# GNN stack on one core: a third of the one-hot columns of a histogram made by POOL during the sort

## The chip, the cores and the metric

The kernel runs on one core of one Trainium2 chip. The metric is the device time of one execution in microseconds (us); the kernel before takes 7943.63 us, the median of three runs.

## The reference

Four graph layers over 100,000 nodes of 64 features and 50,000 edges are applied one after the other, each followed by a residual sum and a layer norm. Every one of them gathers rows of the nodes by `src`, makes a message for each edge and sums the messages by `dst`:

```python
    x = _layernorm(x + _L0_gnn_ref(x, src, dst, edge_type_8, ...), axis=-1)
    x = _layernorm(x + _L1_gnn_ref(x, src, dst, edge_attr_8, ...), axis=-1)
    x = _layernorm(x + _L2_gnn_ref(x, edge_weight, src, dst, ...), axis=-1)
    x = _layernorm(x + _L3_gnn_ref(x, L3_gnn_W, edge_weight, src, dst, edge_type_8), axis=-1)
...
def _segment_sum(src, seg, n):
    return jax.ops.segment_sum(src, seg, n)
```

Only the first 400 us or so of the kernel matter here, in which the edges are sorted by `dst` and the nodes that have any edge are counted and numbered.

## The kernel before

**Preparation.** The edges lie as 128 partitions x 391 columns (`TE` = 391, `T` = 392 with padding). VectorE sorts 65,536 words (a code of `dst` with the edge's number) in two buffers `Wd[0]` and `Wd[1]` of 128 x 512 with a bitonic network: 36 steps within blocks (lines 879 to 889), 9 steps (891, 892), and seven merges (894 to 907), each with two turns through TensorE: VectorE raises `sort_ready`, TensorE transposes four blocks into a bank and raises `sort_turned`, VectorE copies the bank back. A step is one call of `link`: two or four `tensor_tensor` (minimum and maximum), each with both inputs in SBUF, then a wait for their own semaphore `step`.

**The histogram.** The kernel also needs, for each of the 100,000 nodes, whether an edge ends there. TensorE counts that as a sum of outer products over the 391 columns of edges: for column `c_`, VectorE's `mark_column` (lines 814 to 820) compares a row of numbers `iotaH` (float16) with the column's two digits `hotA` and `hotB` (float32, one for each partition) and writes a one-hot tile of 256 and 392 bfloat16 elements into one of eight buffers `hot` (they lie in `attr`). TensorE's `count_to` (lines 1811 to 1818) waits for `hot_made`, multiplies the two halves of 128 with the 392 and adds them up in banks 2 and 3, and raises `hot_used`, for which `mark_column` waits before it writes a buffer again.

**Their order.** `link(..., columns=HOTS)` puts two columns behind the instructions of each sort step, ahead of the wait for the step. The list `hot_ahead` holds how many columns exist at each of the 14 turns, so that TensorE counts just so many ahead of a turn. There are 136 sort steps, so 272 columns are made in the sort, and the other 119 at line 934 (`columns=TE`), after the sort.

**What follows.** Line 933 raises `idx_ready` when the sorted order is known. Two chains leave from there:

- POOL, which has been waiting for it at line 703, issues 392 gathers (line 706) that bring the sorted edges' payload from memory.
- VectorE makes the remaining 119 columns (line 934), waits for `hot_used` (937), numbers the nodes (938 to 969), finds runs of equal `dst` and more (971 to 1046), raises `setup_done`, and goes with the other engines through the pass N1: 98 groups of 1024 nodes, which make the first dense product of all nodes.

They join at the pass R1: VectorE waits for the payload (line 1160), puts fields together and raises `src_ready` (1175); POOL waits for that (line 709) and starts R1's gathers. Fourteen passes follow in order, each after the one before.

Of the kernel before, what the change touches and what calls it, by code (L numbers as in the profile page):

```python
# [9 lines left out]
BF16 = mybir.dt.bfloat16  # L10
F16 = mybir.dt.float16
ALU = mybir.AluOpType
# [3 lines left out]
P = 128  # L16
# [14 lines left out]
def build(nc, a, out):  # L31
# [4 lines left out]
    TE = -(-E // P)  # L36
# [19 lines left out]
    with ctx:  # L56
        def sb(name, shape, dt=F32):
            return ctx.enter_context(nc.sbuf_tensor(name, shape, dt))[tuple(slice(None) for _ in shape)]
# [85 lines left out]
        S = [sb(f"S{s}", [P, G, P]) for s in range(2)]  # L144
        ST = [sb(f"ST{s}", [P, W]) for s in range(2)]
# [42 lines left out]
        HB = G * Q  # L188
        attr_flat, coef3_flat = (t.rearrange("p t b -> p (t b)") for t in (attr, coef3))
        hot = [attr_flat[:, s * 324:(s + 1) * 324].bitcast(BF16) for s in range(8)]  # L190
        iotaH = attr_flat[:, 2592:2592 + HB // 2].bitcast(F16)
        hotA, hotB = srcF[:, 0:TE], ndst[:, 0:TE]
        work = [coef3_flat[:, s * 8 * Q:(s + 1) * 8 * Q] for s in range(4)]
# [39 lines left out]
        bank = [ctx.enter_context(nc.psum_tensor(f"bank{s}", [P, W], F32))[:, :] for s in range(4)]  # L233
# [15 lines left out]
        def sem(name):  # L249
            return ctx.enter_context(nc.semaphore(name))  # L250

        class Count:

            def __init__(self, name, start):
# [7 lines left out]
            pe=["turned", "more_turned", "z_made", "z2_made", "z3_made", "d_made", "termed", "agg_made",  # L262
                "pa_made", "pb_made", "expanded", "hid_made", "hs_made", "proj_made", "c_made", "v_made",
                "rows_made", "fix_made"],
# [3 lines left out]
            dve=["csrc_made", "u_taken", "picked", "marked", "leaky", "leaky2", "leaky3", "d_biased", "weighed",  # L268
                 "halved", "quartered", "reduced", "msg_made", "s_made", "sq_summed", "sq_summed2", "inverted",
                 "inverted2", "normed", "normed2", "s2_made", "same_made", "hs_taken", "scaled", "n_s_made",  # L270
                 "n_sq_summed", "n_inverted", "n_normed",
                 "x3_made", "counted", "slots_put"])
# [137 lines left out]
        lrow_turned = sem("lrow_turned")  # L410
        lrow_made = sem("lrow_made")
        hot_made = sem("hot_made")
        hot_used = sem("hot_used")
        redirected = sem("redirected")
        masks_made = sem("masks_made")
# [69 lines left out]
        MADE = 21  # L485

        HOTS = 2
        hot_ahead, steps_done = [], 36 + 9
        for k in MERGES:
            for more in (k - 9, 9):  # L490
                hot_ahead.append(min(TE, HOTS * steps_done))
                steps_done += more
        hot_ahead.append(min(TE, HOTS * steps_done))
        block = ctx.enter_context(nc.Block())

        @block.sync
# [177 lines left out]
        def _(pool):  # L674
            gp = nc.gpsimd
# [24 lines left out]
                    ).then_inc(made, 1)  # L700


            pool.wait_ge(idx_ready, 1)
            pool.wait_ge(pay_out, 16)
            for t in range(T):
# [5 lines left out]
            for i, q in enumerate(passes):  # L711
# [31 lines left out]
                elif kind == "P":  # L743
                    pool.wait_ge(tgt_ready, 1)
                    for n in range(Q + 5):
# [4 lines left out]
                        if m >= 0:  # L750
                            after("sums_made", m + 1)
                            if m:
                                last = rings["added"][(m - 1) % 4]
# [42 lines left out]
        def _(dve):  # L796
# [5 lines left out]
            hots = [0]  # L802

            def link(*instructions, columns=0):

                for ins in instructions:
                    done[0] += 1
                    ins.then_inc(step, 1)
                for c_ in range(hots[0], min(TE, hots[0] + columns)):
                    mark_column(c_)  # L810
                hots[0] = min(TE, hots[0] + columns)
                dve.wait_ge(step, done[0])

            def mark_column(c_):
                if c_ >= len(hot):
                    dve.wait_ge(hot_used, c_ - len(hot) + 1)
                at = hot[c_ % len(hot)]
                vec.tensor_scalar(at[:, 0:2 * P], iotaH[:, 0:2 * P], hotA[:, c_:c_ + 1], None, ALU.is_equal)
                vec.tensor_scalar(at[:, 2 * P:2 * P + HB], iotaH, hotB[:, c_:c_ + 1], None, ALU.is_equal
                                  ).then_inc(hot_made, 1)  # L820

            link(vec.memset(hI[:, :], PADRAW), vec.memset(Wd[0], PADWORD))
            dve.sem_inc(padded, 1)
            link(vec.memset(big[:, off:off + (3 + R) * TE], 0.0), *[vec.memset(w[:, :], 0.0) for w in
                                                                   (BDl1, BDl2C, ppw, *piw1, *wna, *wes, *wed, *wnb)],
                 vec.memset(zero, 0.0), vec.memset(wet_at, 0.0), *[vec.memset(w[:, :], 1.0) for w in wrw])
# [27 lines left out]
                 vec.tensor_scalar(bI[3], dst_in, 3, None, ALU.bitwise_and))  # L854
            link(vec.tensor_tensor(bI[3], bI[3], bI[2], ALU.bitwise_or), vec.tensor_copy(hotA, bI[0]))
            link(vec.tensor_copy(hotB, bI[3]))


            pI = bits[:, 7:8]
# [10 lines left out]
            at = 0  # L870

            def stage(at, j):
                x = [w.rearrange("p (b t s) -> p b t s", t=2, s=1 << j) for w in Wd]
                lo, hi = x[at][:, :, 0, :], x[at][:, :, 1, :]
                link(vec.tensor_tensor(x[1 - at][:, :, 0, :], lo, hi, ALU.min),
                     vec.tensor_tensor(x[1 - at][:, :, 1, :], lo, hi, ALU.max), columns=HOTS)
                return 1 - at

            for k in range(1, 9):
                for j in range(k - 1, -1, -1):  # L880
                    x = [w.rearrange("p (c r b t s) -> p c r b t s", r=2, t=2, s=1 << j, b=1 << (k - 1 - j))
                         for w in Wd]
                    ins = []
                    for r in range(2):
                        lo, hi = x[at][:, :, r, :, 0, :], x[at][:, :, r, :, 1, :]
                        ins.append(vec.tensor_tensor(x[1 - at][:, :, r, :, r, :], lo, hi, ALU.min))
                        ins.append(vec.tensor_tensor(x[1 - at][:, :, r, :, 1 - r, :], lo, hi, ALU.max))
                    link(*ins, columns=HOTS)
                    at = 1 - at
            link(vec.tensor_scalar(Wd[at], Wd[at], sgn[:, 0:1], None, ALU.mult))  # L890
            for j in range(8, -1, -1):
                at = stage(at, j)
            turns = 0
            for k in MERGES:
# [5 lines left out]
                for j in range(k - 10, -1, -1):  # L900
                    at = stage(at, j)
# [4 lines left out]
                for j in range(8, -1, -1):  # L906
                    at = stage(at, j)
# [13 lines left out]
            ddB, hB, first, new = part[0], part[1], part[2], part[3]  # L921
# [128 lines left out]
            for i, q in enumerate(passes):  # L1050
# [180 lines left out]
                elif kind == "R2":  # L1231
# [41 lines left out]
                    t = Q * G - G + pad - 1  # L1273
# [529 lines left out]
        def _(pe):  # L1803
            te = nc.tensor
# [3 lines left out]
            i64 = ident[0:D, 0:D]  # L1808
            counted = [0]

            def count_to(n):
                for c_ in range(counted[0], n):
                    pe.wait_ge(hot_made, c_ + 1)
                    for h in range(2):
                        ins = te.matmul(bank[2 + h][:, 0:HB], hot[c_ % len(hot)][:, h * P:(h + 1) * P],
                                        hot[c_ % len(hot)][:, 2 * P:2 * P + HB], start=c_ == 0, stop=c_ == TE - 1)
                    ins.then_inc(hot_used, 1)
                counted[0] = max(counted[0], n)


# [1 line left out]
            at = 1  # L1822
            for k in range(1, 9):
                at = (at + k) % 2
            at = (at + 1 + 9) % 2
            for k in MERGES:
                for hops in (k - 9, 9):
# [3 lines left out]
                    for b in range(G):  # L1831
                        ins = te.transpose(bank[turns % 2][:, b * P:(b + 1) * P], Wd[at][:, b * P:(b + 1) * P], ident[:, :])
                    ins.then_inc(sort_turned, 1)
                    at = (at + hops) % 2
            count_to(hot_ahead[turns])
            pe.wait_ge(codes_ready, 1)
            for j, t in enumerate((ddA, hA)):
                for b in range(G):
                    ins = te.transpose(bank[j][:, b * P:(b + 1) * P], t[:, b * P:(b + 1) * P], ident[:, :])
            ins.then_inc(sort_turned, 1)  # L1840
            count_to(TE)

            pe.wait_ge(idx_ready, 1)
            for j in range(2):
                t = part[j]
                te.matmul(bank[6 + j][:, 0:T], shift, t, start=True, stop=False)
                ins = te.matmul(bank[6 + j][:, 1:T], wrap, t[:, 0:T - 1], start=False, stop=True)
# [12 lines left out]
            for k in range(G):  # L1860
                ins = te.transpose(bank[1][0:Q, k * P:(k + 1) * P], part[5][:, k * Q:(k + 1) * Q], ident[:, :])
            ins.then_inc(local_made, 1)
            pe.wait_ge(lrow_made, 1)
            for k in range(G):
                ins = te.transpose(bank[2][:, k * Q:(k + 1) * Q], Wd[1][0:Q, k * P:(k + 1) * P], ident[0:Q, 0:Q])
            ins.then_inc(lrow_turned, 1)
            pe.wait_ge(lcol_ready, 1)
            for k in range(G):
                te.matmul(bank[5][0:Q, k:k + 1], lcol.rearrange("q (g k) -> q k g", k=G)[:, k, :], ident[:, P - 1:P],
                          start=True, stop=True)  # L1870
# [5 lines left out]
            for k in range(G):  # L1876
                ins = te.transpose(bank[0][0:Q, k * P:(k + 1) * P], part[6][:, k * Q:(k + 1) * Q], ident[:, :])
# [4 lines left out]
            for j, w in enumerate(turn_in):  # L1882
                for l in range(3):
                    at = (j % 2 * 3 + l) * D
                    te.transpose(bank[2 + j // 2][:, at:at + D], w[l], i64)
            pe.wait_ge(wet_ready, 1)
            for l in range(3):
                for k in range(G):
                    at = l % 2 * G * D + k * D
                    te.matmul(bank[4 + l // 2][0:G + 1, at:at + D], wet_at[:, l, k, :], i64, start=True, stop=True)  # L1890
            for b in range(R):
                ins = te.transpose(bank[6][0:D, b * D:(b + 1) * D], piw2.rearrange("f (c b) -> f b c", b=R)[:, b, :], i64)
            ins.then_inc(w_turned, 1)
            pe.wait_ge(w_moved, 3)
            for h in range(2):
                for b in range(R):
                    ins = te.matmul(bank[7][h * D:(h + 1) * D, b * D:(b + 1) * D], piw2t[:, b, :], iiw,
                                    start=True, stop=True)
# [3 lines left out]
            for i, q in enumerate(passes):  # L1902
# [85 lines left out]
                elif kind == "R1":  # L1988
                    pe.wait_ge(fields_ready, 1)
                    for j, t in enumerate((srcF, wgt)):  # L1990
                        for k in range(G):
                            ins = te.transpose(bank[2 + j][0:Q, k * P:(k + 1) * P], t[:, k * Q:(k + 1) * Q], ident[:, :])
# [263 lines left out]
                elif kind == "fix":  # L2256
# [3 lines left out]
                    for x in range(2 * G):  # L2260
                        for k in range(G):
                            for s in range(2):
                                ins = te.matmul(bank[0][0:Q, x * D:(x + 1) * D], masks[0:Q, k, s, x, :], LF[:, s, k, :],
                                                start=k == 0 and s == 0, stop=k == G - 1 and s == 1)
# [27 lines left out]
```

## Time and profile before

| | |
|---|---|
| Median of three runs | 7943.63 us (7932.5 to 7958.56) |
| The profiled execution's own time | 7924.67 us |
| Its span, first to last instruction | 7922.9 us |
| Busy: PE, DVE, ACT, POOL | 76%, 62%, 31%, 64% of the span |
| Mean granted clock of TensorE | 0.852 |

PE is TensorE (PEld its weight loads), DVE is VectorE, ACT is ScalarE, POOL is GpSimd, SP the engine that issues most transfers; a q behind a name is that engine's own queue of waits and issues. All times of the trace are in us from the span's start.

### The profile page before, as it was taken

How to read it: one execution, taken by the hardware profiler on the slowest of the kernel's cores; microseconds unless marked ns; L12 is line 12 of the kernel's file. 1: busy time of each engine (PE TensorE's matmuls, PEld its weight loads, DVE VectorE, ACT ScalarE, POOL GpSimd, SP SyncE). 2: the span in 40 equal slices, each digit the busy share in tenths (PEclk: the TensorE clock that was granted, in tenths of full speed). 3: DMA queues.
4: the chain of work that ended last, by engine and by line, in shares of the span. 5: the costliest groups of instructions: out<-in, count | busy, mean ns of one | idle time of the engine just before them, and what ended most of it. 6: DMA issues, size and time to landing. Idle time of an engine off the chain costs nothing. (4 is left out here: it accounts for less than half of the span.)

```text
span 7922.9 us, 130568 instructions
## 1 busy us (share of the span) xinstructions
PE 6009.7 (76%) x32320; PEld 4002.8 (51%) x32320; DVE 4929.2 (62%) x10236; ACT 2467.9 (31%) x5341; POOL 5063.3 (64%) x4778
## 2 busy tenths in 40 slices
PE   5666588677666888888677777779978997988544
PEld 1244466555554433433355555556766675555433
DVE  9855766666664766666577777723423335999444
ACT  0044211011111555555354545422222221222232
POOL 0477277677775788888776666445545554555577
PEclk9799755688887999999898889889989998999555
DMA  4055333355554556555565555458858786555343
GB/s 162 15 165 168 96 74 76 74 115 113 118 114 93 111 107 109 109 104 107 95 161 158 151 157 151 147 117 180 185 135 174 177 180 122 145 146 139 101 126 105
DMA packets 780727, 1006.83 MB, mean 127 GB/s; under 512 B 198210, under 2 KB 410306, under 8 KB 780318
## 3 DMA queue, kind: packets, MB, share of 16 engines
q1 hardware_dynamic: 577322, 829.04, 32.6%
q0 software_dynamic: 195936, 147.78, 20.0%
q10 hardware_dynamic: 7316, 28.33, 0.9%
q8 instruction: 52, 0.85, 0.0%
q14 instruction: 101, 0.83, 0.0%
HBM read 640.09 MB, written 364.49 MB: 127 GB/s over the span
## 5 line engine op out<-in xcount | busy, mean ns | idle before, releaser
L722 POOL DMA_INDIRECT Z<-A,csrcI x1960 | 1966.4, 1003 | 1043.3 <-PE bank L1957 515.0
L756 POOL DMA_INDIRECT A<-sums,tgtI x392 | 642.5, 1639 | 145.5 <-issue 117.6
L706 POOL DMA_INDIRECT big<-pay,hI x392 | 390.4, 996 | 397.9 <-DVEq L933 268.4
L722 POOL DMA_INDIRECT Z<-A,srcI x392 | 424.9, 1084 | 252.2 <-DVE sR L1350 151.5
L1957 PEld LDWEIGHTS bank<-ident,Z 128*128 128x128 f32 x3136 | 461.4, 211 | 230.2 <-issue 230.2
L722 POOL DMA_INDIRECT aux<-XC,srcI x392 | 398.4, 1016 | 243.1 <-issue 105.4
L1955 PE MATMUL bank<-cin,wna 128*128 128x512 f32 x588 | 350.6, 681 | 187.8 <-DMA Z<-A,csrcI 59.9
L722 POOL DMA_INDIRECT Z<-A,UI x392 | 407.8, 1040 | 119.5 <-issue 119.5
L1092 DVE TENSOR_TENSOR aux<-wide,coef 128x512 f32<-128x512 f32 x392 | 252.2, 685 | 371.9 <-PE wide L1935 370.9
L775 POOL DMA_INDIRECT out_x<-sums,dstI x391 | 389.6, 996 | 132.1 <-issue 118.9
L722 POOL DMA_INDIRECT big<-in_x,UI x392 | 387.7, 989 | 119.4 <-issue 119.4
L2079 PE MATMUL bank<-big,msg 128*64 128x512 f32 x784 | 385.6, 638 | 97.1 <-ACT msg L1662 97.1
L1957 PE MATMUL bank<-ident,Z 128*128 128x128 f32 x3136 | 453.7, 292 | 0.0
L1590 ACT COPY sums<-bank 128x256 f32<-128x256 f32 x686 | 253.9, 370 | 583.4 <-DMA out_x<-sums,dstI 289.9
L1585 ACT ACTIVATE tmp<-bank,bns 128x512 f32<-128x512 f32 x294 | 202.1, 688 | 703.6 <-PE bank L1957 703.6
L1076 DVE TENSOR_TENSOR S<-iotaF,lcol 128x512 f32<-128x512 f32 x588 | 402.7, 685 | 12.2 <-issue 8.7
L1342 DVE SCALAR_TENSOR_TENSOR aux<-wide,bn,coef 128x512 f32<-128x512 f32 x294 | 220.6, 750 | 278.6 <-ACT coef L1733 93.5
L1101 DVE TENSOR_TENSOR aux<-aux 128x512 f32<-128x512 f32 (+1 forms) x392 | 376.5, 960 | 12.1
L2251 PE MATMUL bank<-msg,ST 128*128 128x64 f32 x784 | 191.7, 426 | 214.6 <-ACT sums L1590 208.3
L1428 DVE TENSOR_TENSOR msg<-wide,pre 128x256 f32<-128x256 f32 x196 | 83.2, 425 | 430.7 <-ACT pre L1753 430.7
L1965 PE MATMUL bank<-BDC,cin 128*128 128x128 f32 x1568 | 312.6, 281 | 34.9 <-DVE ht L1133 33.8
L2131 PE MATMUL wide<-aux,ST 128*128 128x64 f32 x2352 | 318.8, 279 | 0.3 <-DVE ST L1083 0.3
(406 smaller groups left out, 14817.3 us busy)
## 6 DMA issues: line engine op xcount, KB each, us to landing
rows<-lrow SPq DMA_DIRECT2D x392, 256.0 KB
A<-sums SPq DMA_DIRECT2D x588, 128.0 KB, 3.4
Z<-A SPq DMA_DIRECT2D x588, 128.0 KB
Z<-A,csrcI POOLq DMA_INDIRECT x1960
XC<-big SPq DMA_DIRECT2D x97, 260.0 KB, 2.0
A<-coef ACTq DMA_DIRECT2D x1, 25088.0 KB
X1s<-hout SPq DMA_DIRECT2D x98, 256.0 KB
rows<-srow SPq DMA_DIRECT2D x98, 256.0 KB
```

The lines of the kernel that those rows point to most:

```text
L706: pool.indirect_dma_start(out=pg[:, t, :, :].rearrange("p e f -> p (e f)"), out_offset=None, in_=pay[:, :], in_offset=bass.IndirectOffsetO ...
L722: pool.indirect_dma_start(out=dst(k), out_offset=None, in_=table, in_offset=bass.IndirectOffsetOnAxis(ap=index[:, n * G + k:n * G + k + 1] ...
L756: pool.indirect_dma_start(out=A3[:, :], out_offset=bass.IndirectOffsetOnAxis(ap=tgtI[:, m * G + k:m * G + k + 1], axis=0), in_=sums[m % 4] ...
L775: pool.indirect_dma_start(out=out[:, :], out_offset=bass.IndirectOffsetOnAxis(ap=dstI[0:m, n * G + k:n * G + k + 1], axis=0), in_=sums[n % ...
L1076: sig(vec.tensor_tensor(S[g.r % 2][:, :, :], bc_k(iotaF[:, :], G), lcol[:, cols(g)].unsqueeze(2).to_broadcast([P, G, P]), ALU.is_equal), " ...
L1101: sig(vec.tensor_tensor(y, x[:, :, 0, :], x[:, :, 1, :], ALU.add), "halved")
L1590: sig(sc.copy(flat(sums[g.r]), ps), "sums_made")
L1955: te.matmul(ps, mat[:, :], x, start=True, stop=False)
L1957: ins = te.matmul(col(ps, k), col(Z[g.r].rearrange("p h k d -> p (h k d)"), k), ident[:, :], start=False, stop=k == G - 1)
L1965: te.matmul(col(ps, k), col(x, k), BDC[:, :], start=True, stop=False)
L2079: ins = te.matmul(bank[0][0:D, :], msg[old.r % 2][:, k, :], same[old.r % 2][:, k, :], start=k == 0, stop=k == G - 1)
L2131: ins = te.matmul(hid[:, k * D:(k + 1) * D], col(ST[m.r % 2], k), HS[m.r % 2][:, k, :], start=False, stop=k == G - 1)
```

## The change

POOL makes 130 of the 391 columns (`POOLS = TE // 3`), ahead of its wait for `idx_ready`; VectorE makes the other 261 (`OWN`), two behind each sort step as before until they are used up. POOL has four buffers of its own (`pool_hot`, in `S` and `ST`, which the sort doesn't use). A new semaphore `hot_ready` tells POOL that the digits are there. TensorE counts a column of POOL's after each second one of VectorE's; the two helpers `used_of_own` and `used_of_pool` turn a column's number into the count of `hot_used` at which its buffer is free.

```diff
+        pool_hot = [t[:, 0:324].bitcast(BF16) for t in (*(x.rearrange("p g w -> p (g w)") for x in S), *ST)]
...
+        POOLS = TE // 3
+        OWN = TE - POOLS
+        assert OWN >= 2 * POOLS
+
+        def used_of_own(c_):
+
+            return c_ + 1 + min(POOLS, c_ // 2)
+
+        def used_of_pool(c_):
+            return 3 * (c_ + 1)
...
-                hot_ahead.append(min(TE, HOTS * steps_done))
+                hot_ahead.append(min(OWN, HOTS * steps_done))
...
+            pool.wait_ge(hot_ready, 1)
+            for c_ in range(POOLS):
+                if c_ >= len(pool_hot):
+                    pool.wait_ge(hot_used, used_of_pool(c_ - len(pool_hot)))
+                at = pool_hot[c_ % len(pool_hot)]
+                gp.tensor_scalar(at[:, 0:2 * P], iotaH[:, 0:2 * P], hotA[:, OWN + c_:OWN + c_ + 1], None, ALU.is_equal)
+                gp.tensor_scalar(at[:, 2 * P:2 * P + HB], iotaH, hotB[:, OWN + c_:OWN + c_ + 1], None, ALU.is_equal
+                                 ).then_inc(pool_hot_made, 1)
...
             pool.wait_ge(idx_ready, 1)
...
-                for c_ in range(hots[0], min(TE, hots[0] + columns)):
+                for c_ in range(hots[0], min(OWN, hots[0] + columns)):
...
-                    dve.wait_ge(hot_used, c_ - len(hot) + 1)
+                    dve.wait_ge(hot_used, used_of_own(c_ - len(hot)))
...
             link(vec.tensor_copy(hotB, bI[3]))
+            dve.sem_inc(hot_ready, 1)
...
+            def count_in(hot_, c_, first, last):
+                for h in range(2):
+                    ins = te.matmul(bank[2 + h][:, 0:HB], hot_[c_ % len(hot_)][:, h * P:(h + 1) * P],
+                                    hot_[c_ % len(hot_)][:, 2 * P:2 * P + HB], start=first, stop=last)
+                ins.then_inc(hot_used, 1)
+
             def count_to(n):
                 for c_ in range(counted[0], n):
                     pe.wait_ge(hot_made, c_ + 1)
...
+                    count_in(hot, c_, c_ == 0, c_ == OWN - 1)
+                    if c_ % 2 == 1 and c_ // 2 < POOLS:
+                        pe.wait_ge(pool_hot_made, c_ // 2 + 1)
+                        count_in(pool_hot, c_ // 2, False, False)
                 counted[0] = max(counted[0], n)
...
-            count_to(TE)
+            count_to(OWN)
```

## Rows read from the trace of the kernel before

**Rows 1.** Waits up to 450 us, and around R1's start: engine, line, waited for, total, times, longest.
```profile
POOL big L706 <- DVEq L933: 268.4, 1, 268.4
PEld bank L1815 <- DVE attr L819: 224.0, 370, 3.5
...
POOL aux L722 <- DVEq L1175: 99.0, 1, 99.0
```

**Rows 2.** Busy time of each engine by stretch of time.
```profile
core 0: us, PE busy (x) PEld busy (x) DVE busy (x) ACT busy (x) POOL busy (x), PEclk, DMA share, GB/s
48.00:268.00 220.00, 139.35 (x546) 40.25 (x544) 203.98 (x802) 7.89 (x10) 0.00 (x0) 0.87 0.36 142
268.00:390.00 122.00, 80.41 (x382) 36.48 (x382) 96.07 (x346) 9.21 (x34) 91.95 (x79) 0.75 0.10 19
540.00:690.00 150.00, 104.43 (x659) 74.56 (x658) 87.22 (x180) 73.81 (x150) 111.31 (x117) 1.00 0.52 167
690.00:840.00 150.00, 104.64 (x656) 74.33 (x655) 87.30 (x180) 73.45 (x150) 76.43 (x81) 1.00 0.50 164
```

**Rows 3.** Timeline at the join of the two chains: start, us, engine, line, operation, [idle before].
```profile
793.28 0.94 POOL L706 DMA_INDIRECT big<-pay,hI  x1 [0.31 <-issue]
...
883.61 0.69 DVE L1116 TENSOR_TENSOR hout<-sR,rs 128x512 f32<-128x512 f32 x1
886.95 1.13 DVE L1161 TENSOR_TENSOR aux<-big,dstB 128x392 f32<-128x392 f32 x1 [2.65 <-DMA X1s<-hout]
...
892.49 0.36 DVE L1174 CAST srcI<-srcF 128x392 int32<-128x392 f32 x1
...
893.18 1.69 POOL L722 DMA_INDIRECT aux<-XC,srcI  x1 [98.95 <-DVEq L1175]
```

**Rows 4.** VectorE's timeline from the end of the sort to N1.
```profile
274.07 0.36 DVE L934 TENSOR_SCALAR dstB<-aux 128x392 f32<-128x392 f32 x1
274.35 0.28 DVE L818 TENSOR_SCALAR attr<-attr,srcF 128x256 bf16<-128x256 f16 x1
...
324.97 0.31 DVE L819 TENSOR_SCALAR attr<-attr,ndst 128x392 bf16<-128x392 f16 x1
325.95 1.04 DVE L939 COPY coef<-bank 128x392 f32<-128x392 f32 x2 [0.67 <-PE bank L1815]
...
384.97 0.17 DVE L1151 COPY big<-coef 128x8 f32<-128x8 f32 x1 [11.10 <-ACT fold L1545]
```

**Rows 5.** VectorE's groups up to 268.6 us.
```profile
L819 DVE TENSOR_SCALAR attr<-attr,ndst 128x392 bf16<-128x392 f16 x272 | 85.1, 313 | 0.0
L818 DVE TENSOR_SCALAR attr<-attr,srcF 128x256 bf16<-128x256 f16 x272 | 75.3, 277 | 0.0
L875 DVE TENSOR_TENSOR aux<-aux 128x256 f32<-128x256 f32 x100 | 41.6, 416 | 0.5
...
L886 DVE TENSOR_TENSOR aux<-aux 128x128 f32<-128x128 f32 x72 | 20.6, 287 | 0.0
```

**Rows 6.** VectorE's groups from 270 to 340 us.
```profile
L819 DVE TENSOR_SCALAR attr<-attr,ndst 128x392 bf16<-128x392 f16 x119 | 36.8, 309 | 0.0
L818 DVE TENSOR_SCALAR attr<-attr,srcF 128x256 bf16<-128x256 f16 x119 | 33.3, 280 | 0.0
```

**Rows 7.** One sort step with its two columns on VectorE, and the next step's start.
```profile
265.61 0.41 DVE L875 TENSOR_TENSOR aux<-aux 128x256 f32<-128x256 f32 x1
265.95 0.41 DVE L876 TENSOR_TENSOR aux<-aux 128x256 f32<-128x256 f32 x1
266.28 0.27 DVE L818 TENSOR_SCALAR attr<-attr,srcF 128x256 bf16<-128x256 f16 x1
266.48 0.31 DVE L819 TENSOR_SCALAR attr<-attr,ndst 128x392 bf16<-128x392 f16 x1
266.71 0.27 DVE L818 TENSOR_SCALAR attr<-attr,srcF 128x256 bf16<-128x256 f16 x1
266.90 0.31 DVE L819 TENSOR_SCALAR attr<-attr,ndst 128x392 bf16<-128x392 f16 x1
267.14 0.41 DVE L875 TENSOR_TENSOR aux<-aux 128x256 f32<-128x256 f32 x1
```

**Rows 8.** POOL's groups of the whole span: its instructions that read or write SBUF themselves.
```profile
L696 POOL IOTA spare<- 128x392 int32 x1 | 1.3, 1255 | 0.0
...
L734 POOL TENSOR_SCALAR_AFFINE_SELECT big<-big 128x512 f32<-128x512 f32 x1 | 0.6, 612 | 0.1
...
L682 POOL TENSOR_SCALAR_AFFINE_SELECT ident<-ident 128x128 f32<-128x128 f32 x1 | 0.3, 285 | 0.2 <-POOL notfirst L679 0.2
```

**Rows 9.** Line 706's gathers alone in two stretches: busy (x), clock, DMA share, GB/s.
```profile
274.00:325.00 51.00, 41.89 (x30) 0.94 0.06 8
400.00:500.00 100.00, 72.93 (x77) 1.00 0.52 166
```

**Rows 10.** Line 1215, a small copy within SBUF, over all of R1.
```profile
L1215 DVE CAST csrcI<-aux x98: 154/170/458, 941.9 to 1442.1; 128x4 f32 x88, 128x4 int32<-128x4 f32 x10
```

**Rows 11.** TensorE's timeline around a turn of the sort.
```profile
96.81 0.94 PE L1815 MATMUL bank<-attr 128*128 128x392 bf16 x4 [0.59 <-DVE attr L819]
...
107.76 5.71 PE L1815 MATMUL bank<-attr 128*128 128x392 bf16 x16 [2.01 <-DVE attr L819]
113.86 0.93 PE L1815 MATMUL bank<-attr 128*128 128x392 bf16 x4 [0.39 <-DVE attr L819]
```

More of the change, by code:

```diff
@@ L412, in build @@
         hot_made = sem("hot_made")
+        hot_ready = sem("hot_ready")
+        pool_hot_made = sem("pool_hot_made")
         hot_used = sem("hot_used")
@@ L490, in build @@
             for more in (k - 9, 9):
-                hot_ahead.append(min(TE, HOTS * steps_done))
+                hot_ahead.append(min(OWN, HOTS * steps_done))
                 steps_done += more
-        hot_ahead.append(min(TE, HOTS * steps_done))
+        hot_ahead.append(min(OWN, HOTS * steps_done))
         block = ctx.enter_context(nc.Block())
@@ L808, in link @@
                     ins.then_inc(step, 1)
-                for c_ in range(hots[0], min(TE, hots[0] + columns)):
+                for c_ in range(hots[0], min(OWN, hots[0] + columns)):
                     mark_column(c_)
-                hots[0] = min(TE, hots[0] + columns)
+                hots[0] = min(OWN, hots[0] + columns)
                 dve.wait_ge(step, done[0])
@@ L1813, in count_to @@
                     pe.wait_ge(hot_made, c_ + 1)
[L1814 to L1817, printed above, removed]
+                    count_in(hot, c_, c_ == 0, c_ == OWN - 1)
+                    if c_ % 2 == 1 and c_ // 2 < POOLS:
+                        pe.wait_ge(pool_hot_made, c_ // 2 + 1)
+                        count_in(pool_hot, c_ // 2, False, False)
                 counted[0] = max(counted[0], n)
```

## The prediction

> **What bounds the kernel now.** The change touches only what lies before R1, so the page's shares of the whole span say little; I asked which wait ends last there. The view of waits shows POOL idle for 268 us until line 933 (the sorted order is known), and again for 99 us until line 1175, which starts R1 [rows 1]. Two chains lead from line 933 to that point, and the timeline at their join tells which is later [rows 3]: POOL's last payload gather ends at 794.2, N1's last VectorE instruction at 884.3, and line 1161 starts 2.65 us behind it, released by N1's last store. So the payload has been there for some 90 us, and what sets R1's start, and with it all passes behind, is VectorE's chain: sort, leftover columns, numbering, N1. Within it VectorE is busy for 204 of 220 us of the sort, while POOL does nothing and TensorE mostly waits for columns [rows 1, 2]. Behind the sort VectorE runs without a gap from the first leftover column at 274.35 to the last at 324.97, and line 939 starts at 325.95 [rows 4]. N1 keeps its pace with or without gathers beside it: 659 matmuls in 540 to 690, with 117 gathers, and 656 in 690 to 840, with 81 [rows 2]. Whatever VectorE gains or loses before N1 therefore reaches the end of the kernel whole.
>
> **What is removed.** Of 391 columns 272 lie in the sort and 119 behind it [rows 5, 6]; afterwards all 261 of VectorE's fit into the sort (two for each of 136 steps). A column costs VectorE not its two durations (0.28 and 0.31 us, they overlap) but the distance of two columns: 266.28 to 266.71, 0.43 us [rows 7]; over the leftover ones 324.97 + 0.31 − 274.35 = 50.9 us for 119, 0.428 each [rows 4].
>
> - Behind the sort: line 939 can follow line 934 at about 274.5 instead of 325.95: 51.4 us.
> - In the sort: 272 − 261 = 11 columns, 4.7 us.
>
> Together 56.1 us off VectorE's chain, if nothing is put in their place. `hot_ready` is an increment on VectorE's queue, counted as nothing (a tenth of a us at most).
>
> **What is added on POOL.** 130 columns of two `tensor_scalar`, of 256 and 392 elements. The trace has no such instruction on POOL. The nearest one that reads and writes SBUF is the affine select: 285 ns for 128 elements, 612 for 512, that is 0.85 ns for an element above 176 fixed [rows 8]. That gives 394 + 510 = 0.90 us a column, 117 us for all, of which 0.55 us a column (72 us) is elements. POOL's longest instruction of such a size is an iota of 392 elements with 1.26 us [rows 8]; by that rate a column would be 2.1 us. POOL has from about 23 us to the end of the sort, 1.6 us or more for each column, and the step on VectorE takes 1.53 us (265.61 to 267.14) [rows 7]. By the affine select POOL keeps pace; by the iota it doesn't.
>
> **What that costs VectorE.** If the two engines could work in SBUF side by side, nothing. The trace says that they get in each other's way. Line 706's gathers come every 100 / 77 = 1.30 us beside N1, but every 51 / 30 = 1.70 us while VectorE makes columns back to back [rows 9]: POOL loses 0.40 us at each. In the other direction line 1215, a copy of four elements, takes 170 ns in the middle and up to 458 beside POOL's work [rows 10]. Against it: columns take as long beside gathers as without them, 309 and 313 ns [rows 5, 6]. But a gather's own work in SBUF is a few indices and descriptors; a column is 648 elements. I take it that each of POOL's instructions keeps VectorE's out for the time in which it works on elements, at the least, and for all its duration at the most: 72 to 117 us over the 130 columns, and 95 in the middle. VectorE has an instruction ready at nearly any moment, so there is no idle time to absorb it; only its 16 idle us in 220 [rows 2], in the turns, could.
>
> The page "SBUF — State Buffer" of the Trainium skill, section "Who interferes with whom", has a rule for this: VectorE shares one pair of SBUF ports with GpSimd; a VectorE instruction in a two-port mode (a 16-bit `tensor_scalar` can be one), or one with two SBUF inputs against a GpSimd instruction that reads SBUF, excludes the other for its whole length. The columns are of the first kind, the sort's minima and maxima of the second, so by the page the whole sort is exposed; it speaks against this change. The slowed gathers [rows 9] agree; no row shows the size in VectorE's direction. With the rule the balance is the forecast below, without it the gain of the first rival.
>
> **TensorE.** It gets six matmuls a step instead of four. At 2.4 GHz four take 0.93 us, so six some 1.4, under 1.53; at 1.2 GHz, granted for a few us after a turn, 16 take 5.71, so six 2.14 [rows 11]. In such a stretch of 6 us it falls behind by about one step, and the eight buffers hold four steps; it has caught up at the next turn. Cost: nothing to 1 us at each of 14 turns, taken as nothing. It would be up to 136 x 0.61 = 83 us if the clock stayed low throughout, against which the rows around 97 and 114 speak.
>
> **Waits added.** POOL's column loop stands ahead of its wait for line 933, with 392 gathers queued behind. It cannot be late by itself: TensorE needs POOL's column 130 before the last transposes, so `idx_ready` comes after it anyhow. The gathers start 4.7 us earlier and 95 later, and lose their 30 slow steps (30 x 0.4 = 12 us): they end near 794.2 − 4.7 + 95 − 12 = 873, and N1 at 884.3 − 56 + 95 = 923. Both shift with the same 95, so N1 stays last by 50 us whatever that number is; the payload is no new wait. SP's and ScalarE's work between 270 and 390 hangs on VectorE and moves with it.
>
> **Sum.** −51.4 − 4.7 + 95 = +39 us. On the profiled execution's 7924.67 us (span 7922.9 and 1.8 around it) that is 7964; its median of runs lies 19 us higher, 7943.63, so the forecast is 7983.
>
> **Rivals.**
>
> - *Side by side* (the other sign). POOL's instructions delay VectorE not at all or by up to 15 us: −56 to −41, about 7892. For it: columns unharmed beside gathers [rows 5, 6]. Place: the 136 steps of the sort; it decides below 56 / 130 = 0.43 us lost for each of POOL's columns.
> - *Only the columns collide, not the minima and maxima.* Columns are 0.86 of a step's 1.53 us [rows 7], 56%: 0.56 x 95 = 53 us lost, net −3, 7941. What is slowed in the trace is slowed beside columns; no row shows minima beside POOL.
> - *POOL is slower than the affine select.* At 1.3 to 2.1 us a column VectorE loses 130 to 190 us, or waits for POOL through `hot_used`: +75 to +130, about 8045. For it: the iota [rows 8].
>
> The page "GPSIMD Engine Reference" of the Trainium skill, section "Elementwise — side-by-side cycle accounting", gives 1.8 cycles an element at 1.2 GHz as the best of a simple loop; estimated from that, a column has 0.97 us of elements and the sum would be −56 + 126 = +70, between forecast and third rival. No row shows it.
>
> **Chances.** The forecast's case (+16 to +61) 0.45; side by side 0.22; only columns 0.18; POOL slower 0.15. Within 0.3% is 24 us, about what a measurement can tell here: 7920 to 7967. Faster takes the first rival and 0.04 of the second: 0.26. Same takes 0.12 of the second and the low end of the forecast's case, 0.09: 0.21. Slower gets the rest, 0.53. The range reaches down to side by side, 7890, and up to POOL's slower case without its far end, 8050; the forecast's own is 7960 to 8005.
>
> **What would show it.** VectorE's line of 392 elements with 261 instructions and none behind the sort; POOL with 130 + 130 `tensor_scalar` of some 0.4 and 0.5 us. Right: a sort step of about 2.2 us instead of 1.53 (idle ahead of VectorE's instructions, or longer ones), the first gather near 365 instead of 274, line 939's counterpart right behind, R1's first gather near 932 instead of 893. A step still near 1.55 us would prove the first rival; VectorE waiting for `hot_used` the third; the wait for the payload ending behind N1 would break my claim on the join. I would be wrong first in VectorE's loss for each of POOL's columns.

## The result and the profile after

The change makes the kernel slower by half a per cent: 7989.39 us (median of 8 runs, 7972.33 to 8012.91) against 7952.44 us before (8 runs beside them, 7932.5 to 7982.22), a ratio of 1.0046 with a 95% interval from 1.0029 to 1.0063. The forecast was +39 us; it is +37 between the medians.

The timeline of the kernel after shows the places that the prediction named: the end of the sort, the payload's first and last gather, N1's last VectorE instruction, R1's first gather.

```profile
359.17 0.36 DVE L960 TENSOR_SCALAR dstB<-aux 128x392 f32<-128x392 f32 x1
359.37 1.24 POOL L731 DMA_INDIRECT big<-pay,hI  x1 [12.09 <-DVEq L959]
...
865.14 0.94 POOL L731 DMA_INDIRECT big<-pay,hI  x1 [0.30 <-issue]
918.76 0.69 DVE L1142 TENSOR_TENSOR hout<-sR,rs 128x512 f32<-128x512 f32 x1
...
928.33 1.69 POOL L747 DMA_INDIRECT aux<-XC,srcI  x1 [62.25 <-DVEq L1201]
```

The sort ends 85.1 us later (359.17 against 274.07 [rows 4]). Behind it nothing is left to count, so the copy that was line 939 starts at 359.57, 33.6 later, and N1's last instruction and R1's first gather are both 35.15 later [rows 3]. The payload's last gather ends at 866.1, 53 us before N1 does: N1 stayed last. So 35 us arise ahead of R1. The profiled span is 50.0 us longer (7972.9 against 7922.9); the other 15 are spread over what follows, and single runs of this kernel differ by up to 40.

The groups of the first 500 us (as rows 5: count, then busy us and mean ns) say where the sort's time went:

```profile
L844 DVE TENSOR_SCALAR attr<-attr,ndst 128x392 bf16<-128x392 f16 x261 | 108.8, 417 | 0.0
L843 DVE TENSOR_SCALAR attr<-attr,srcF 128x256 bf16<-128x256 f16 x261 | 106.4, 407 | 0.0
L724 POOL TENSOR_SCALAR S<-attr,ndst 128x392 bf16<-128x392 f16 x66 | 95.8, 1451 | 0.0
L723 POOL TENSOR_SCALAR S<-attr,srcF 128x256 bf16<-128x256 f16 x66 | 72.8, 1103 | 17.2 <-DVEq L882 17.2
L902 DVE TENSOR_TENSOR aux<-aux 128x256 f32<-128x256 f32 x100 | 51.3, 513 | 0.0
L901 DVE TENSOR_TENSOR aux<-aux 128x256 f32<-128x256 f32 x100 | 42.1, 421 | 0.6
...
L913 DVE TENSOR_TENSOR aux<-aux 128x128 f32<-128x128 f32 x72 | 31.3, 434 | 0.0
L912 DVE TENSOR_TENSOR aux<-aux 128x128 f32<-128x128 f32 x72 | 20.6, 286 | 0.0
```

The columns are longer (313 to 417 ns and 277 to 407 [rows 5]), and so are the maxima, lines 902 and 913: 415 to 513 and 287 to 434. The minima, lines 901 and 912, are as they were (421 against 416, 286 against 287 [rows 5]). Over both sets of buffers POOL's records add up to 2.53 us for a column; they overlap a little, and its 130 columns from 23.12 to 347.28 us are 2.49 each, where I had taken 0.90.

The stretch of rows 2, moved to POOL's time, shows POOL without a pause. The view of waits shows two waits of VectorE for TensorE at the turns, of 15.3 and 14.0 us, that were 9.9 and 5.6 before, with a third of 0.7 that is now 1.5. It also shows TensorE waiting 18 times for a column of POOL's, 19.2 us in all:

```profile
48.00:345.00 297.00, 189.19 (x775) 63.95 (x774) 267.20 (x795) 7.89 (x10) 297.00 (x239) 0.87 0.27 105
```

```profile
DVE aux L925 <- PE bank L1864: 15.3, 7, 3.1
DVE aux L931 <- PE bank L1864: 14.0, 7, 2.5
PE bank L1839 <- POOL S L724: 10.6, 10, 1.4
PE bank L1839 <- POOL ST L724: 8.6, 8, 1.4
```

There is no wait of VectorE for `hot_used`. But TensorE counts POOL's columns ahead of each turn, so a late one delays the turn: two of TensorE's waits for POOL end at 284.72 and 322.47 us, and the waits of VectorE that end just behind them, at 285.70 and 323.45, are its longest, 3.05 us each. Most of the lost time lies inside VectorE's instructions. One sort step in the timeline (start, us, engine, line), with the two POOL instructions that fall into it:

```profile
43.27 0.28 DVE L912 TENSOR_TENSOR aux<-aux 128x128 f32<-128x128 f32 x1
43.47 0.28 DVE L913 TENSOR_TENSOR aux<-aux 128x128 f32<-128x128 f32 x1
43.58 1.45 POOL L724 TENSOR_SCALAR S<-attr,ndst 128x392 bf16<-128x392 f16 x1
43.67 0.28 DVE L912 TENSOR_TENSOR aux<-aux 128x128 f32<-128x128 f32 x1
43.87 0.59 DVE L913 TENSOR_TENSOR aux<-aux 128x128 f32<-128x128 f32 x1
44.39 0.27 DVE L843 TENSOR_SCALAR attr<-attr,srcF 128x256 bf16<-128x256 f16 x1
44.59 0.55 DVE L844 TENSOR_SCALAR attr<-attr,ndst 128x392 bf16<-128x392 f16 x1
45.01 1.03 POOL L723 TENSOR_SCALAR S<-attr,srcF 128x256 bf16<-128x256 f16 x1
45.06 0.49 DVE L843 TENSOR_SCALAR attr<-attr,srcF 128x256 bf16<-128x256 f16 x1
45.48 0.31 DVE L844 TENSOR_SCALAR attr<-attr,ndst 128x392 bf16<-128x392 f16 x1
45.71 0.28 DVE L912 TENSOR_TENSOR aux<-aux 128x128 f32<-128x128 f32 x1
```

The step, from one line 912 at 43.27 to the next at 45.71, takes 2.44 us; before it took 1.66 here. Three VectorE instructions are 0.2 to 0.3 us longer than their like (0.59, 0.55 and 0.49 instead of 0.28, 0.31 and 0.28), together 0.76 of the 0.78 that the step lost, and the others are as short as before although POOL is in the middle of an instruction.

### The profile page after: what moved, and what is told of

It reads as the page before. It is cut to its first block and busy times, and to the rows that moved or that the text cites. A ratio compares the mean times of both kernels' runs of the same rounds, so it can differ in the third digit from the quotient of the medians.

```text
span 7972.9 us, 130569 instructions
## 1 busy us (share of the span) xinstructions
PE 6007.9 (75%) x32320; PEld 3999.4 (50%) x32320; DVE 4950.4 (62%) x9976; ACT 2463.2 (31%) x5341; POOL 5368.6 (67%) x5038
## 5 line engine op out<-in xcount | busy, mean ns | idle before, releaser
L1102 DVE TENSOR_TENSOR S<-iotaF,lcol 128x512 f32<-128x512 f32 x588 | 403.3, 686 | 17.0 <-issue 15.3
```

Of the source, the lines that this page charges most:

```text
L1102: sig(vec.tensor_tensor(S[g.r % 2][:, :, :], bc_k(iotaF[:, :], G), lcol[:, cols(g)].unsqueeze(2).to_broadcast([P, G, P]), ALU.is_equal), " ...
```

## The experiments

Two theories were on record. P: POOL's access to SBUF holds VectorE out, so much for each of its columns, whether anybody waits for them or not. W: VectorE waits because POOL's column comes too late. All runs are compared with the kernel before on the same chip; its medians were 7911.27, 7916.77, 7946.47 or 7952.44 us, so only ratios and shifts are compared across them. Later theories, on which instructions collide and by what the loss goes, stand with their runs. "The sort's end" is the counterpart of line 934 (274.07 before).

**1. POOL does the same instructions, and nobody reads them.** The kernel before, with 130 pairs added:

```diff
+            pool.wait_ge(hot_ready, 1)
+            for c_ in range(TE // 3):
...
+                gp.tensor_scalar(at[:, 0:2 * P], iotaH[:, 0:2 * P], ones[:, c_ % P:c_ % P + 1], None, ALU.is_equal
+                                 ).then_inc(extra_made, 1)
+                gp.tensor_scalar(at[:, 2 * P:2 * P + HB], iotaH, ones[:, c_ % P:c_ % P + 1], None, ALU.is_equal
+                                 ).then_inc(extra_made, 1)
```

> The kernel before, with 130 extra pairs of POOL's tensor_scalar (256 and 392 elements, same form, into the same four buffers) made while VectorE sorts; nobody reads them, VectorE makes all 391 columns itself as before, and neither TensorE nor VectorE waits for POOL in the sort. POOL's work is extra; the outputs are the reference's. Theory P (ports): it is POOL's access to SBUF that holds VectorE out, 0.69 us for each of POOL's columns (90 us over 130 in the changed kernel), whether anyone waits for them or not: the first payload gather comes 90 us later than before, near 364 us, a sort step takes 2.3 to 2.4 us instead of 1.53 to 1.66, columns and minima get longer, total +85 to +95 us, ratio about 1.011. Theory W (pace): VectorE is held back only because POOL's column takes 2.5 us and TensorE waits for it before it frees VectorE's buffers: here the sort stays as before (line 933 at 274 us), the gathers start when POOL is done, near 305 to 350 us, still end before N1, total within 5 us of before.

Measured: 8003.2 us against 7911.27, ratio 1.0115 [1.0086, 1.0145]. The sort ends at 355.50, 81.4 us later: 0.626 us for each pair. VectorE's maxima (lines 891 and 902) are as long as in the change and the columns nearly so, 119 of them lying behind POOL's work (up to 500 us):

```profile
L833 DVE TENSOR_SCALAR attr<-attr,ndst 128x392 bf16<-128x392 f16 x391 | 153.3, 392 | 0.0
L832 DVE TENSOR_SCALAR attr<-attr,srcF 128x256 bf16<-128x256 f16 x391 | 151.6, 388 | 0.0
L713 POOL TENSOR_SCALAR S<-attr,ones 128x392 bf16<-128x392 f16 x66 | 96.7, 1466 | 0.0
L711 POOL TENSOR_SCALAR S<-attr,ones 128x256 bf16<-128x256 f16 x66 | 71.9, 1090 | 17.1 <-DVEq L871 17.1
L891 DVE TENSOR_TENSOR aux<-aux 128x256 f32<-128x256 f32 x100 | 52.8, 528 | 0.0
L902 DVE TENSOR_TENSOR aux<-aux 128x128 f32<-128x128 f32 x72 | 31.2, 433 | 0.0
```

P holds: the loss is there although nobody waits for POOL. W, as the whole of the loss, falls. The balance closes as well: VectorE's waits for TensorE at the turns are 12.6 + 8.3 + 1.5 = 22.4 us here, 30.8 in the change and 16.2 before. Without them the sort lost 81.4 − 6.2 = 75.2 us here and 89.8 − 14.6 = 75.2 in the change (85.1, and 4.7 for the 11 columns fewer in its sort): 0.58 us for each of POOL's columns inside VectorE's instructions. The windows agree: VectorE is busy for 230.96 us from 26 us to the sort's end before and for 306.11 here, 75.15 more. The change's further 8.4 us are at TensorE's turns, where it waits for POOL's columns. How much of the 14.6 us there is POOL's lateness can't be read exactly, since the granted clock in the sort was 0.88 before, 0.87 in the change and 0.70 here.

**2. Half the share for POOL.**

```diff
-        POOLS = TE // 3
+        POOLS = TE // 6
...
-            return c_ + 1 + min(POOLS, c_ // 2)
+            return c_ + 1 + min(POOLS, c_ // 4)
```

> The changed kernel with 65 columns on POOL (a sixth, one behind each four of VectorE's) instead of 130. VectorE makes 272 in the sort as before and 54 behind it instead of 119. Theory P: the sort grows by 65 x 0.69 = 45 us, 65 columns behind it fall away, 65 x 0.428 = 28 us: +17 us in total, first gather near 319 us. Theory W: POOL needs 65 x 2.5 = 163 us, less than the sort's 243, so nobody waits: first gather at 274 us, total -28 us, ratio 0.9965.

Measured: 7917.75 against 7911.27, ratio 1.0008 [0.9993, 1.0022]. The sort ends 33.4 us later for 65 columns, 0.51 each; the counterpart of line 939 is 5.7 us later, R1's first gather 8.6. Theory P had expected 45 us in the sort and +17 in all, theory W −28; the direction is P's, the size is smaller. Why a column costs less than in the change (POOL now waited for buffers in between) wasn't tried further; it still costs more than the 0.428 that it saves. A smaller share makes the loss smaller, not a gain.

**3. The gain alone.** VectorE's 261 columns and none by POOL. 130 columns of edges are left out of the count, so later passes work on other nodes (8012.56 us in all), and only the times up to R1 can be read.

```diff
-        POOLS = TE // 3
-        OWN = TE - POOLS
+        OWN = TE - TE // 3
```

> The kernel before with only VectorE's 261 columns; the other 130 are made by nobody, so the histogram is incomplete and the rows that depend on it are not the reference's. It measures the gain alone. Both theories: -4.7 us in the sort (11 columns) and -51.4 behind it, first gather at 269.5 us, R1's first gather at 837 instead of 893 us, total -56 us, ratio 0.993. If the payload's gathers now end behind N1, less.

```profile
270.18 1.04 DVE L940 COPY coef<-bank 128x392 f32<-128x392 f32 x2
...
836.77 1.68 POOL L723 DMA_INDIRECT aux<-XC,srcI  x1 [58.64 <-DVEq L1176]
```

Line 939's counterpart starts 55.8 us earlier than before, and R1 56.4. The 56 us were there to be had, and all of them reach R1.

**4. Which of VectorE's instructions collide: the sort alone, then the columns alone.** Experiment 1 with all of VectorE's columns behind the sort.

```diff
-        HOTS = 2
+        HOTS = 0
```

> As e1_uncoupled, but VectorE puts none of its columns into the sort (HOTS = 0) and makes all 391 behind it: POOL's 130 extra pairs meet first a sort of minima and maxima alone, then columns alone. Theory P with all of VectorE's work exposed: in both stretches instructions get longer, the sort of 243 - 272 x 0.428 = 127 us grows by about 0.69 us for each column that POOL makes in it (some 60, to about 165 us), the columns behind it come every 0.6 us or more instead of 0.428 as long as POOL works. Only the columns exposed (two-port mode alone): minima keep 287 and 416 ns and the sort takes 127 us, only columns get longer. Theory W: all durations as before.

The timeline within the sort, where VectorE has only minima and maxima:

```profile
61.34 0.92 POOL L711 TENSOR_SCALAR S<-attr,ones 128x256 bf16<-128x256 f16 x1
61.47 0.48 DVE L901 TENSOR_TENSOR aux<-aux 128x128 f32<-128x128 f32 x1
61.87 0.28 DVE L902 TENSOR_TENSOR aux<-aux 128x128 f32<-128x128 f32 x1
...
62.24 1.36 POOL L713 TENSOR_SCALAR S<-attr,ones 128x392 bf16<-128x392 f16 x1
...
62.59 0.48 DVE L901 TENSOR_TENSOR aux<-aux 128x128 f32<-128x128 f32 x1
```

The sort took 173.8 us (26.35 to 200.16). Undisturbed it would be 132.0: 248.4 in the kernel before, less 272 columns of 0.428. 70 of POOL's pairs lie within it: 41.8 / 70 = 0.60 us each. Here it is the minima (line 901) that are long, in the change it was the maxima: which instruction is caught isn't fixed by its being a minimum or a maximum. Behind the sort, four columns on VectorE took 2.38 us instead of 1.71, 0.67 us lost for each of POOL's pairs. Both kinds collide, and at about the same price. (7994.93 us, one run.)

**5. POOL writes only.** 390 pairs of `memset` of the same sizes in place of the 130 pairs.

```diff
+                gp.memset(at[:, 0:2 * P], 0.0).then_inc(extra_made, 1)
+                gp.memset(at[:, 2 * P:2 * P + HB], 0.0).then_inc(extra_made, 1)
```

> As e1_uncoupled, but POOL's extra work is 390 pairs of memsets of 256 and 392 elements, which write SBUF and read nothing (estimated from POOL's memsets of 128 and 512 elements at some 0.3 and 0.4 us, 275 us in all). Theory R (VectorE's minima collide with POOL's reads, its columns with anything of POOL's): minima keep their 287 and 416 ns, columns get longer. Theory B (any access of POOL's holds out any of VectorE's two-input instructions): both get longer. If neither does, it is POOL's reading alone that costs VectorE time.

```profile
L830 DVE TENSOR_SCALAR attr<-attr,srcF 128x256 bf16<-128x256 f16 x391 | 168.2, 430 | 0.0
L831 DVE TENSOR_SCALAR attr<-attr,ndst 128x392 bf16<-128x392 f16 x391 | 137.9, 353 | 0.0
L889 DVE TENSOR_TENSOR aux<-aux 128x256 f32<-128x256 f32 x100 | 41.3, 413 | 0.0
L900 DVE TENSOR_TENSOR aux<-aux 128x128 f32<-128x128 f32 x72 | 20.3, 282 | 0.0
L712 POOL MEMSET S<- 128x392 bf16 x196 | 100.7, 514 | 0.0
```

Minima and maxima are as before (the maxima above have 413 and 282 ns against 415 and 287 [rows 5]); the columns are longer. That fits a two-input instruction of VectorE that collides only with POOL's reading, and a column that collides with its writing too; that it is the read which makes the difference is argued, since `memset` differs from `tensor_scalar` in more than that. The price is small: the sort ends 11.3 us later for some 333 pairs made in it, 0.03 us each against 0.626. Behind the sort the columns come every 0.485 us instead of 0.428 with one pair in 0.97, 0.11 us a pair. So nearly all of experiment 1's loss isn't the writing's. (7931.53 us, one run.)

**6. Half the elements.** Experiment 1 with 128 and 196 elements instead of 256 and 392.

```diff
+                gp.tensor_scalar(at[:, 0:P], iotaH[:, 0:P], ones[:, c_ % P:c_ % P + 1], None, ALU.is_equal
...
+                gp.tensor_scalar(at[:, 2 * P:2 * P + HB // 2], iotaH[:, 0:HB // 2], ones[:, c_ % P:c_ % P + 1], None, ALU.is_equal
```

> As e1_uncoupled, but POOL's 130 extra pairs have half the elements, 128 and 196 instead of 256 and 392. In e1_uncoupled a pair cost VectorE 0.63 us. Theory E (the loss goes by elements): 0.32 us a pair, sort 41 us longer than before, line 933 near 315 us. Theory I (it goes by instructions): still about 0.6 us a pair as long as POOL works, line 933 near 350 us if POOL's instructions keep their length.

```profile
L713 POOL TENSOR_SCALAR S<-attr,ones 128x196 bf16<-128x196 f16 x66 | 54.4, 825 | 0.0
L711 POOL TENSOR_SCALAR S<-attr,ones 128x128 bf16<-128x128 f16 x66 | 50.1, 759 | 17.0 <-DVEq L871 17.0
...
309.12 0.36 DVE L949 TENSOR_SCALAR dstB<-aux 128x392 f32<-128x392 f32 x1
```

The sort ends 35.0 us later, 0.27 for a pair instead of 0.626. The loss goes by elements, 0.83 to 0.97 ns for each that POOL handles, and not by instructions: their number is the same, and the loss fell by 57%. POOL's pair became 38% shorter, so its duration alone, with the part that doesn't depend on elements, fits less well. (7966.53 us, one run.)

**7. float32 in and out on POOL.** Experiment 1 with POOL's numbers and tiles in float32.

```diff
+                gp.tensor_scalar(pool_wide[c_ % 4][:, 0:n_], numbers[:, 0:n_], ones[:, c_ % P:c_ % P + 1], None,
+                                 ALU.is_equal).then_inc(extra_made, 1)
```

> As e1_uncoupled (nobody waits for POOL), with POOL's 260 extra tensor_scalar of 256 and 392 elements in float32, from float32 into float32, instead of float16 into bfloat16. If the 2.5 ns an element in e1_uncoupled comes from the 16-bit types, the pair falls from 2.5 us to about the 0.9 us of the affine select; if it is the price of this instruction on POOL, it stays. If VectorE's loss goes by the elements that POOL moves and not by how long POOL takes, it stays at about 0.6 us a pair in both cases, and line 933 comes near 355 us.

```profile
L712 POOL TENSOR_SCALAR S<-rows,ones 128x392 f32<-128x392 f32 x65 | 95.8, 1474 | 0.0
L712 POOL TENSOR_SCALAR S<-rows,ones 128x256 f32<-128x256 f32 x65 | 71.4, 1098 | 17.5 <-DVEq L870 17.5
```

POOL's durations and VectorE's loss (82.9 us, 0.638 a pair) are those of 16 bits, so it goes by elements and not by bytes. The price belongs to this instruction on POOL, not to the type. (8037.66 us, one run, against 7946.47.)

**8. The helper is ScalarE.** 64 columns made by ScalarE from about 170 us on, as the distance of digit and number and then 1 − distance cut at zero; VectorE makes 327, POOL none.

```diff
+                    sc.activation(t[:, 0:2 * P], iotaH[:, 0:2 * P], ACT.Abs, bias=hotA[:, OWN + i:OWN + i + 1], scale=-1.0
+                                  ).then_inc(far_made, 1)
...
+                    sc.activation(act_hot[j % len(act_hot)][:, 0:2 * P + HB], far[j % len(far)][:, 0:2 * P + HB],
+                                  ACT.Relu, bias=ones[:, 0:1], scale=-1.0).then_inc(act_hot_made, 1)
```

> The kernel before, with 64 columns made by ScalarE instead of POOL, from about 170 us on, in the four buffers and two steps: the distance of number and digit (Abs of digit minus number), then Relu of 1 minus distance. VectorE makes 327. If what delays VectorE is the SBUF access that it shares with POOL, ScalarE costs it nothing: sort as before (first gather at 274 us), 64 x 0.428 = 27 us less behind it, ratio 0.9966. If any third engine that works in SBUF or any longer queue at TensorE delays the sort as POOL did (0.6 us a column), it is +11 us instead. ScalarE's column is estimated at 1.7 us from its copies of 512 elements (0.58 to 0.63 us); above 1.9 us TensorE would wait for it.

Measured: 7884.46 against 7916.77, ratio 0.9961 [0.9944, 0.9977].

```profile
L835 DVE TENSOR_SCALAR attr<-attr,ndst 128x392 bf16<-128x392 f16 x327 | 102.2, 313 | 0.0
L892 DVE TENSOR_TENSOR aux<-aux 128x256 f32<-128x256 f32 x100 | 41.5, 414 | 0.0
...
L1561 ACT ACTIVATE S<-rows,ones 128x648 bf16<-128x648 f16 x32 | 26.4, 823 | 4.1 <-PE bank L1850 4.0
```

VectorE's instructions have the durations of before (313 and 414 ns), the sort ends 0.8 us later, line 939's counterpart starts 24.2 us earlier, and R1 starts at 871.57, 21.6 earlier. The idea of the change, columns on another engine, was right; the engine wasn't.

**9. More of them, earlier.** 96 columns on ScalarE from about 108 us on, ahead of its zero stores (the clearing of `A`, 25 MB), which then fall behind the sort.

```diff
+        ACTS = 96
...
+            act.wait_ge(hot_made, 1)
+            for i in range(ACTS + 1):
```

> As e6_scalar_late with 96 columns on ScalarE, placed ahead of its issue of the zero stores, from about 107 us on. Sort as before, 96 x 0.428 = 41 us less behind it, ratio 0.9948. What could take it back: the 25 MB of zero stores now move to 270 to 340 us, beside the payload's gathers and the start of N1; the gathers have some 40 us to spare.

Measured: 7892.8 against 7916.77, ratio 0.9975 [0.9963, 0.9988]. Line 939's counterpart comes 36.2 us earlier, R1 only 17.0. Two things lie between. The DMA engines are taken to 102% of their time, at 395 GB/s, where it was 10% and 19 GB/s before (first line, columns as in [rows 2]). And issuing the zero stores holds ScalarE's own queue from 287.90 to 353.23 us (57.18 of them for one store, second line), ahead of its copies of the weights. TensorE waits 18.7 us for the first of these (line 1561), and VectorE waits 29.5 us for the last ahead of N1 (line 1578), where it waited 11.10 before [rows 4]:

```profile
290.00:330.00 40.00, 13.32 (x41) 7.30 (x39) 32.11 (x64) 0.00 (x0) 31.46 (x29) 0.59 1.02 395
...
287.90 57.18 ACTq L1554 DMA_DIRECT2D A<-coef  x1
...
368.27 0.18 DVE L1167 COPY big<-coef 128x8 f32<-128x8 f32 x1 [29.54 <-ACT fold L1578]
```

The first load of N1 is issued only at 361.30, behind these stores. So it is ScalarE's queue that made N1 late by the trace's waits; that a contest for the DMA engines took any part isn't shown.

**10. The same, the zero stores issued by SP during the sort.**

```diff
+            sp.dma_start(A3[0:full * 16 * P, :].rearrange("(c p k) d -> p c (k d)", p=P, k=16),
+                          zero.unsqueeze(1).to_broadcast([P, full, 16 * D])).then_inc(zeroed, 16)
...
-            act.dma_start(A3[0:full * 16 * P, :].rearrange("(c p k) d -> p c (k d)", p=P, k=16),
-                          zero.unsqueeze(1).to_broadcast([P, full, 16 * D])).then_inc(zeroed, 16)
```

> As e8_scalar_early (96 columns on ScalarE from 107 us on), but the zero stores are issued from SP's queue behind its loads of weights, from about 166 us on, so that they are done before the gathers and N1 begin. If e8_scalar_early lost 19 of its 36 us because those stores fell beside N1, this one keeps them: the step behind the histogram at 290 us as there, R1's first gather near 857 instead of 876 us, ratio 0.9952 to 0.9958. If N1 was late for another reason, R1 stays at 876.

Measured: 7921.24 against 7946.47, ratio 0.9963 [0.9950, 0.9976].

```profile
290.00:330.00 40.00, 12.11 (x38) 6.60 (x36) 32.23 (x64) 0.00 (x0) 31.47 (x29) 0.58 0.12 22
...
860.41 1.69 POOL L748 DMA_INDIRECT aux<-XC,srcI  x1 [77.48 <-DVEq L1201]
```

The instruction ahead of N1 is there at 348.3 instead of 368.3 in run 9 (its wait is 10.8 us instead of 29.5), and R1 starts 32.8 us earlier than before, 16 earlier than in 9. The run takes the stores both off ScalarE's queue and away from that time, so by itself it doesn't part the two; the waits in run 9's trace do. VectorE's records are longer here (columns 304 and 341 ns, the small minima 350) while the sort ends at 273.45, no later than before: a record's length alone is no loss, the distance between instructions is. The whole kernel gains 25 us between the medians. The intervals of 8 and 10 overlap; which of the two is faster is open.

## Why the prediction was right

- *The join.* Right: N1 was last by 53 us (forecast 50), and shifts ahead of N1 passed to R1 whole in experiment 3 (−55.8 and −56.4) and in the change (+33.6 and +35.15).
- *What is removed, 56.1 us.* Right: 55.8 at the copy and 56.4 at R1 by experiment 3.
- *VectorE's loss, 95 us.* Measured 89.8: 75.2 inside its instructions, and 14.6 at the turns. My lower bound, POOL's time on elements at 0.85 ns each, gave 72 us and lies near the first part: 0.58 us a column is 0.9 ns for each of 648 elements. That was luck: POOL spends about 2.7 ns on an element of this instruction, and my rule with that time would have given 130 x 648 x 2.7 ns = 227 us at the least. A duration that was too short and a rule that was too harsh made up for each other. The middle between the bounds was right for another reason again, the turns.
- *POOL's column, 0.90 us.* The term that failed. It is 2.49 us (130 columns from 23.12 to 347.28 us). The affine select was the wrong neighbour; the iota's 2.1 us was nearer and still too low. "POOL keeps pace" was false in the sense of the step before: POOL works without a pause until 347 us, and its columns fit into the sort only because that became 85 us longer. TensorE waited 19.2 us for them.
- *The third rival.* Its condition came true and its price didn't. Its own sum doesn't follow from what it says: at 1.3 to 2.1 us a column the whole duration is 169 to 273 us, not 130 to 190. VectorE loses only 0.58 of POOL's 2.49 us inside its instructions; had the whole duration counted, it would have lost 130 x 2.5 = 325 us. Experiment 6 speaks against duration as what counts. Its other half, a wait for POOL, came true at the turns and not at `hot_used`, and cost a part of 14.6 us. The page "SBUF — State Buffer" of the Trainium skill, section "Who interferes with whom", has the kinds right (experiments 4 and 5 fit it: two-input instructions against POOL's reads only, columns against its writes as well), but the whole length for which it has one exclude the other isn't what was measured. By the trace VectorE starts a column at 44.59 us while POOL's instruction of 43.58 to 45.03 is under way, and is delayed by about 0.9 ns for each element. The 0.97 us that I estimated for a column's elements from the page "GPSIMD Engine Reference" of the Trainium skill, section "Elementwise — side-by-side cycle accounting", are far from the 1.75 that 648 elements at 2.7 ns come to.
- *Side by side, and only the columns collide.* Both fall: the first with experiment 1 (81.4 us lost with nobody waiting), the second with experiment 4 (minima and maxima alone lose 0.60 us a pair).
- *TensorE, taken as nothing.* Wrong in size: 14.6 us more at the turns, where its waits for POOL's columns end; experiment 1, with none of these in its count, has 6.2 more at a lower granted clock. It stood against 95 − 75 = 20 us too much elsewhere, and was hidden in the sum.
- *The gathers.* First at 359 (forecast 365), last ended at 866 (873): POOL was never the path.

What stays open: from VectorE's first to its last start of line 1116 and its counterparts, N1 took 484.6 us before and 487.8 in the change, but 493.7, 493.1, 496.7 and 495.6 in experiments 1, 4, 5 and 6; experiment 7, with as much extra work on POOL as 1, has 486.8. The trace says where it goes: in stretches of a lower granted clock. Before, the clock was 1.00 in all of N1, with 73 of VectorE's instructions in its first 60 us; in experiment 5 it was 0.94 there, with 69. Why the clock fell in these runs is open. Nor is it shown whether any of the 15 us of the profiled span behind R1 belong to the change.

## What to carry to other kernels

An engine that is idle isn't free if its work delays the engine that sets the end: price the helper by what it takes from that engine, and compare it with what it saves (here 0.69 us against 0.43 for a column). The cheapest way to know is to let the helper do the work uselessly beside the unchanged kernel; that one run would have decided this change. And look for a helper of another kind: ScalarE's columns are slow too (0.82 us for the last of three instructions alone) but cost VectorE nothing that its trace shows, and that gave 0.4%. Look also at what a helper's queue holds up behind the work it is given, as in experiment 9.

## What the runs showed of the hardware

- POOL's `tensor_scalar` with a compare took 759, 1098 and 1474 ns on average for 128, 256 and 392 elements beside VectorE's sort, about 2.7 ns an element, in float16 to bfloat16 and in float32 alike; the affine select before it had 0.85 [rows 8]. The shortest of 256 and 392 elements were 911 and 1251 ns (experiment 1).
- Beside it, single VectorE instructions are 0.2 to 0.3 us longer and those between them aren't; in sum 0.83 to 0.97 ns for each element of POOL's. Write-only `memset` (514 ns for 392 elements) leaves minima and maxima alone and costs columns 0.11 us for a pair of 648 elements.
- Gathers and columns slow each other, and which of them yields isn't fixed: gathers 1.70 us apart with columns 0.428 apart in the kernel before [rows 9], 1.39 with 0.46 in experiment 1.
- ScalarE's instructions in SBUF beside VectorE's left its durations unchanged within 2 ns (experiment 8).
- The issue of one zero store held ScalarE's queue for 57.18 us (experiment 9).
